# One product per edge chunk of an attention layer moved from VectorE to GpSimd

## What was changed

`spread` is no longer made by VectorE. GpSimd makes it, with the same operands and the same result, in the body of chunk c for chunk c+2, ahead of that body's gathers for chunk c+4 (and for chunks 0 and 1 after the first four rounds of gathers). It waits on a new semaphore that `paired` raises, and raises another, for which TensorE waits before it transposes the chunk, beside the semaphore that it waited for before. VectorE's own counter of finished steps has one step fewer.

```diff
--- before.py
+++ after.py
@@ -1469,7 +1469,7 @@
 
     s = names(m, "win_ready onehot_ready dst_psum added weights_psum weights_ready x_ready turned "
                  "turned_copied values_psum alpha_ready gated z_ready zs_ready mask_ready mask_psum max_ready exp_ready back_psum "
-                 "attended_ready summed staged chained turns sp_turns stored0 stored1 ld0 ld1 ld2 ld3 "
+                 "attended_ready summed staged chained turns sp_turns paired_ready spread_ready stored0 stored1 ld0 ld1 ld2 ld3 "
                  "yld0 yld1 yld2 yld3 yld4 yld5 yld6 yld7",
               "g0 g1 g2 g3")
     gathered, loaded = [s["g0"], s["g1"], s["g2"], s["g3"]], [s["ld0"], s["ld1"], s["ld2"], s["ld3"]]
@@ -1564,11 +1564,23 @@
                             out=xj[b][:, t, :], out_offset=None, in_=m.src_ext,
                             in_offset=IndirectOffsetOnAxis(ap=src_cols[b][:, t:t + 1], axis=0)).then_inc(gathered[b], 16)
 
+                def spread(c, b8, b2):
+
+                    pool.wait_ge(s["paired_ready"], c + 1)
+                    nc.gpsimd.tensor_tensor(
+                        xs[b2][:, :, 0:3, 0:S], xs[b2][:, :, 4, 0:S].unsqueeze(2).to_broadcast([P, TPC, 3, S]),
+                        ycol[b8][:].rearrange("p (t k) -> p t k", k=NY8)[:, :, 1:4].unsqueeze(3).to_broadcast([P, TPC, 3, S]),
+                        ALU.mult).then_inc(s["spread_ready"], 1)
+
                 for b in range(NB):
                     gather(b, 0, b)
+                for c in range(2):
+                    spread(c, c, c)
 
                 def body(i, j):
                     c = i * 8 + j
+                    if remaining(c) >= 2:
+                        spread(c + 2, (j + 2) % 8, j % 2)
                     if remaining(c) >= NB:
                         gather(c + NB, i * 2 + j // NB + 1, j % NB)
                 chunk_pairs(pool, body)
@@ -1708,8 +1720,9 @@
                     dve.wait_ge(s["weights_ready"], c * 2 + 2 + 2)
                     dve.wait_ge(s["added"], c * 2 + 2 + 2 * NB)
                     dve.wait_ge(y_loaded[b8], use8 * 16)
-                    return link.add(tt(xs[b2][:, :, 3:5, 0:S], msg[b2][:, :, 0:S].unsqueeze(2).to_broadcast([P, TPC, 2, S]),
-                                       weight[b2][:].rearrange("p t (j b) -> p t j b", b=P)[:, :, :, 0:S], ALU.mult))
+                    tt(xs[b2][:, :, 3:5, 0:S], msg[b2][:, :, 0:S].unsqueeze(2).to_broadcast([P, TPC, 2, S]),
+                       weight[b2][:].rearrange("p t (j b) -> p t j b", b=P)[:, :, :, 0:S], ALU.mult
+                       ).then_inc(s["paired_ready"], 1)
 
                 def crossed(b8, b2):
                     for j, k in ((0, 1), (1, 3), (2, 5)):
@@ -1717,10 +1730,6 @@
                                         msg[b2][:, :, S + j * V:S + (j + 3) * V].rearrange("p t (d c) -> p t d c", d=3),
                                         y_of(b8)[:, :, k:k + 3].unsqueeze(3).to_broadcast([P, TPC, 3, V]), ALU.mult))
                     return n
-
-                def spread(b8, b2):
-                    tt(xs[b2][:, :, 0:3, 0:S], xs[b2][:, :, 4, 0:S].unsqueeze(2).to_broadcast([P, TPC, 3, S]),
-                       y_of(b8)[:, :, 1:4].unsqueeze(3).to_broadcast([P, TPC, 3, S]), ALU.mult)
 
                 def differ(b2):
                     return link.add(tt(msg[b2][:, :, S + 6 * V:S + 9 * V].rearrange("p t (d c) -> p t d c", d=3),
@@ -1754,28 +1763,24 @@
                     find(c, c)
                 message(0, 0, 0, 0, 0)
                 message(0, 0, 0, 0, 1)
-                n1 = paired(0, 0, 1, 0)
+                paired(0, 0, 1, 0)
                 n2 = crossed(0, 0)
-                link.wait(n1)
-                spread(0, 0)
                 link.wait(n2)
                 differ(0)
                 link.wait(dots())
                 vectors(0)
                 message(1, 0, 1, 1, 0)
                 message(1, 0, 1, 1, 1)
-                n1 = paired(1, 1, 1, 1)
+                paired(1, 1, 1, 1)
                 dve.wait_ge(s["x_ready"], 1)
                 n2 = crossed(1, 1)
-                link.wait(n1)
-                spread(1, 1)
                 link.wait(n2)
                 differ(1)
                 dots()
                 message(2, 0, 2, 0, 0)
                 message(2, 0, 2, 0, 1)
                 prologue = link.n
-                each, ahead = 13, 6
+                each, ahead = 12, 5
 
                 def body(i, j):
                     c, left, b2 = i * 8 + j, remaining(i * 8 + j), j % 2
@@ -1809,7 +1814,7 @@
                     if left >= 3:
                         message(c + 3, u3, b3, (j + 1) % 2, 0)
                     if left >= 2:
-                        k1 = paired(c + 2, y2, u2, b2)
+                        paired(c + 2, y2, u2, b2)
                     dve.wait_ge(s["mask_psum"], c + 1)
                     n3 = link.add(red(top[:], p_mask, AX.X, ALU.max, negate=True))
                     ts(zz[:, :, V:96], zz[:, :, V:96], 0.5, 0.5, ALU.mult, ALU.add).then_inc(s["zs_ready"], 1)
@@ -1817,8 +1822,6 @@
                     ts(m.slot_top[:, bass.ds(c, 1)], top[:], BIG, None, ALU.min).then_inc(s["max_ready"], 1)
                     if left >= 2:
                         k2 = crossed(y2, b2)
-                        link.wait(k1)
-                        spread(y2, b2)
                     if left >= 4:
                         find(c + 4, (j + 4) % 8)
                     if left >= 3:
@@ -1921,6 +1924,7 @@
                     parts(c, 0, c, c % 2, 1)
                 turn_onehot(3, 3, 3, 1)
                 pe.wait_ge(s["x_ready"], 1)
+                pe.wait_ge(s["spread_ready"], 1)
                 for t in range(TPC):
                     turn_tile(TPC + t, t, 0, t % 2)
                     values(TPC + t, t)
@@ -1935,6 +1939,7 @@
                         parts(c + 3, use3, b3, next2, 0)
                     if left >= 1:
                         pe.wait_ge(s["x_ready"], c + 2)
+                        pe.wait_ge(s["spread_ready"], c + 2)
                         turn_tile(k, 0, next2, buf[0])
                         turn_tile(k + 1, 1, next2, buf[1])
 
```

## The computation

```python
def ref(node, rbf, rsh, gamma_s, ..., edge_index):       # x: 3125 nodes x 160, 100000 edges
    s, v = node[:, :CS], node[:, CS:].reshape(n, CV, 3)   # CS = 64, CV = 32
    s_n, v_n = _equiv_layernorm(s, v, gamma_s, beta_s, gamma_v)
    src, dst = (edge_index[0], edge_index[1])
    msg_s = (s_n @ Ws_src)[src] + (s_n @ Ws_dst)[dst]
    msg_v = einsum('ncx,cd->ndx', v_n, Wv_src)[src] + einsum('ncx,cd->ndx', v_n, Wv_dst)[dst]
    y0, y1 = (rsh[:, 0], rsh[:, 1:4])
    w1 = rbf @ W_rbf
    m1_s, m1_v = _cg_tp(msg_s, msg_v, y0, y1, w1[...], ...)
    a = (m1_s @ W_alpha).reshape(e, H, AS_)
    ...                                                   # leaky ReLU, softmax over the edges of a node
    val_s = m1_s @ Ws_val
    val_v = einsum('ecx,cd->edx', m1_v, Wv_val)
    ...                                                   # gate, second product, sums by dst

def _cg_tp(s, v, y0, y1, w_ss, w_sv, w_vs, w_vv0, w_vv1):
    out_s = concatenate([w_ss * s * y0[:, None], w_vv0 * (einsum('eci,ei->ec', v, y1) / SQRT3)], axis=-1)
    out_v = concatenate([(w_sv * s)[:, :, None] * y1[:, None, :],          # the product of the change
                         w_vs[..., None] * v * y0[:, None, None],
                         w_vv1[..., None] * (cross(v, y1[:, None, :]) / SQRT2)], axis=1)
    return (out_s, out_v)
```

## The kernel as it stood

| | before |
|---|---|
| median of 3 runs | 8258.15 us (8246.17 to 8281.54) |
| the profiled execution | 8260.95 us, span 8259.2 us |
| TensorE busy, of the span | 6473.1 us (78%) |
| VectorE busy | 5283.1 us (64%) |
| ScalarE busy | 2913.8 us (35%) |
| GpSimd busy | 4200.9 us (51%) |
| mean granted TensorE clock | 0.822 |

### One profiled run, no edit

One profiled execution on the slowest core, in us unless ns is written; L12 is line 12 of the kernel. 1 busy time (PEld: TensorE's weight loads), 2 busy tenths in 40 slices (PEclk: granted clock), 3 DMA queues, 4 the chain that ended last, 5 costly groups with the idle time before them and its releaser, 6 DMA issues. The chain is left out here.

```text
span 8259.2 us, 127662 instructions
## 1 busy us (share of the span) xinstructions
PE 6473.1 (78%) x33231; PEld 4779.9 (58%) x33231; DVE 5283.1 (64%) x11101; ACT 2913.8 (35%) x8245; POOL 4200.9 (51%) x3585
## 2 busy tenths in 40 slices
PE   5599999999958759999976999995555555548887
PEld 1488888888847625555552555554344444446776
DVE  2599999999963436666642666663343444438988
ACT  1366666666613314444422444442111111112222
POOL 0345444445442107777721777772188888880000
PEclk9999999999968859999965999996566666666766
DMA  0333333333327613333311333332366666650000
GB/s 35 122 84 85 86 85 84 86 85 86 87 71 198 189 43 67 68 68 68 68 50 53 71 71 71 71 71 52 117 88 88 89 88 88 89 78 15 11 10 15
DMA packets 525354, 629.70 MB, mean 76 GB/s; under 512 B 142514, under 2 KB 423834, under 8 KB 515410
## 3 DMA queue, kind: packets, MB, share of 16 engines
q0 software_dynamic: 256400, 324.13, 22.6%
q1 hardware_dynamic: 268738, 303.37, 12.1%
HBM read 411.09 MB, written 216.07 MB: 76 GB/s over the span
## 5 line engine op out<-in xcount | busy, mean ns | idle before, releaser
L305 POOL DMA_INDIRECT L_e_xj<-table,L_e_src_cols x1568 | 1597.4, 1019 | 977.0 <-ACT L_e_src_cols L245 526.1
L892 POOL DMA_INDIRECT by_src<-L_e_message,L_e_index x784 | 1242.6, 1585 | 409.6 <-DVE L_e_index L945 170.9
L406 PE MATMUL L_e_acc<-L_e_feat,L_e_onehot 128*128 128x384 f32 x3136 | 1215.5, 534 | 101.8 <-DVE L_e_feat L367 96.5
L956 PE MATMUL L_e_mixed<-L_e_same,L_e_weighted 128*120 128x128 f32 x1568 | 390.8, 428 | 734.7 <-DVE L_e_weighted L929 734.7
L406 PEld LDWEIGHTS L_e_acc<-L_e_feat,L_e_onehot 128*128 128x128 f32 x3136 | 607.2, 204 | 551.8 <-issue 268.3
L1563 POOL DMA_INDIRECT L_ae_xj<-src_ext,L_ae_src_cols x784 | 767.7, 979 | 241.1 <-issue 240.8
L956 PEld LDWEIGHTS L_e_mixed<-L_e_same,L_e_weighted 128*120 128x120 f32 x1568 | 331.3, 306 | 804.3 <-DVE L_e_weighted L929 804.3
L383 PEld LDWEIGHTS L_e_wgt<-L_cl_fc,L_e_hidden 64*128 64x128 f32 x3136 | 502.2, 188 | 321.6 <-issue 318.4
L1559 POOL DMA_INDIRECT L_ae_dst_win<-dst_ext,L_ae_win x196 | 217.3, 1109 | 798.4 <-DMA L_ae_scal<-in_a 652.6
L383 PE MATMUL L_e_wgt<-L_cl_fc,L_e_hidden 64*128 64x192 f32 x3136 | 618.6, 338 | 0.0
L1888 PEld LDWEIGHTS L_ae_ps_val<-L_al_val_v,L_ae_xT 128*128 128x128 f32 x4704 | 615.5, 194 | 0.0
(11 more groups left out here) (358 smaller groups left out, 14543.5 us busy)
## 6 DMA issues: line engine op xcount, KB each, us to landing
slots<-L_ae_stage SPq DMA_DIRECT2D x196, 320.0 KB, 3.0
L_ag_raw<-slots SPq DMA_DIRECT2D x49, 1280.0 KB
L_e_src_row<-in_src_rows SPq DMA_DIRECT2D x196, 256.0 KB, 3.6
L_e_xj<-table,L_e_src_cols POOLq DMA_INDIRECT x1568
L_e_window<-sums SPq DMA_DIRECT2D x196, 75.0 KB, 2.2
L_ae_xj<-src_ext,L_ae_src_cols POOLq DMA_INDIRECT x784
by_src<-L_e_message,L_e_index POOLq DMA_INDIRECT x784, 3.5
sums<-L_ut_tables SPq DMA_DIRECT2D x1, 10000.0 KB, 25.2
```

The costliest lines, as they stand in the source:

```text
L305: nc.gpsimd.indirect_dma_start(out=xj[b][:, t, :], out_offset=None, in_=table, in_offset=IndirectOffsetOnAxis(ap=src_cols[b][:, t:t + 1], ...
L406: mm = nc.tensor.matmul(acc[b2][:, 0:4 * MID], onehot[j % 2][:, t, :], feat[j % 2][:, t, :, :].rearrange("p k c -> p (k c)"), start=(j % G ...
L892: nc.gpsimd.indirect_dma_start(out=m.by_src[t], out_offset=IndirectOffsetOnAxis(ap=index[b][:, t:t + 1], axis=0), in_=message[b][:, t, :], ...
L956: mm = nc.tensor.matmul(mixed_ps[b % 2][0:KW, t * P:(t + 1) * P], weighted[b % 2][:, t, :, :].rearrange("p n k -> p (n k)"), same[b % 2][: ...
```

## Expected

TensorE and VectorE together were taken to bound the first layer's edge phase. Direction products 1.2 us later against 0.95 us saved gave plus 52 us over 196 chunks; forecast 8310 us, range 8200 to 8390.

## Measured

The edit cost 7.1% of the run time.

| | before | after |
|---|---|---|
| median | 8269.85 us (8246.17 to 8281.99, 4 runs) | 8855.72 us (8838.59 to 8861.36, 4 runs) |
| ratio, 95% interval | | 1.0709 (1.0677 to 1.0740) |
| profiled execution, span | 8259.2 us | 8853.2 us |
| pair product, first to last of the 196 chunks | 289.8 to 2296.8 us | 290.2 to 2886.4 us |
| a chunk (that stretch over 195) | 10.29 us | 13.31 us |

The kernel is 586 us slower, and the edge phase of the first layer alone is 589 us longer (2596.2 against 2007.0 us). The rest of the kernel took as long as before within some 5 us.

A forecast was written before the change was run, and what follows sets the result against it.

The forecast's parts named there:

- two engines that keep each other from SBUF: First layer's edge phase: GpSimd's product delays VectorE's three direction products by 1.2 us a chunk, if both cannot read SBUF.
- GpSimd has room at the product's place: GpSimd, idle for microseconds ahead of the gather at 1508.72, could run the product from 1505.92 until about 1507.9.
- The product's size: GpSimd's 768-element product: estimated at 1.9 us, three times a memset's 0.84 ns an element.
- the prediction's own sum: VectorE, per chunk: 1.2 us later against 0.95 us saved, given as plus 0.27 us, plus 52 us in all.
- The other side of the forecast: Both engines run freely, VectorE's saved 0.95 us shortens the cycle until TensorE binds: 8210 us; chance of faster 0.25.
- about half of 93 us: Gain expected if engines run freely; 93 us is the cap from TensorE's 23 idle us in 500, over 196 chunks.

## Looking back

### Why the prediction was wrong

**The main cause: a ring through GpSimd, the gathers' transfers, TensorE and VectorE.** The moved product of chunk c+2 was put on GpSimd ahead of the gathers of chunk c+4, and it waits for VectorE's pair product of chunk c+2 (`paired`, which makes its input). That pair product stands on VectorE behind the message addition of chunk c+3, which adds TensorE's result (the target part of the message) to the gathered rows and so needs that result, which needs the gathered rows of chunk c+3. So each round of gathers now starts only when the round before has landed and been used: 6.2 us of gathers, 2.6 us until TensorE starts, 1.5 us to the message, 1.25 us on VectorE, 1.7 us for the product, 13.3 us a chunk where 10.3 us were enough. 196 chunks of 3.0 us are about the 586 us (8855.72 against 8269.85, ratio 1.0709). With only the wait in that place and the product back on VectorE the kernel took 8820.96 us (ratio 1.0649); with the wait and no product on either engine 8717.36 us (ratio 1.0534); with the product on GpSimd but behind the gathers 8303.38 us (ratio 1.0036). Nearly all of the loss is the order's, not the work's. The forecast had the kernel slower, and it is slower, but that is luck: the forecast came from two engines that keep each other from SBUF, and that accounts for some 30 of the 586 us at most.

**The step that failed: that GpSimd has room at the product's place.** The prediction saw GpSimd idle for 3.85 us ahead of a gather at 1508.72 us, saw the pair product end at 1505.92 us, and put the product between. But an in-order engine's idle time is only usable by work whose input is there already at that point of its program. Counted from the start of the phase, the gather at 1508.72 us was that of chunk 120, and the pair product that of chunk 117; the program puts the product of 117 ahead of the gather of 119, which had started at 1498.63 us, 7.3 us before the pair product ended. GpSimd ran almost a whole chunk further ahead than the picture of one chunk suggested, and that lead is what kept the gathers off the path. TensorE used those rows 13.5 us after the gather's start (1512.10 us), where gathers and landing need about 8.3 us (6.26 and 2.06); so there were, as an estimate from these, some 5.2 us of lead to give, and the change asked for 9.0 (from 7.3 us ahead of the pair product's end to 1.7 us behind it). In means over the stretch TensorE now starts on the rows 4.3 us later behind that pair product (10.5 against 6.2 us), and 1.3 us came back behind TensorE's start (2.8 us to the end of the next pair product, where it was 4.0): the 3.0 us a chunk.

**Right in kind, but with another instruction and as the smaller effect: the two engines shut each other out.** The prediction held that VectorE's direction products (`crossed`, three of 128x384 elements) would be kept from SBUF by GpSimd's product, for 1.2 us a chunk against 0.953 us saved, plus 52 us in all (its own 1.2 less 0.95 is 0.25 us a chunk, 49 us). With the gathers put first, where the ring is cut, VectorE's 128x256 scalar operation took 1.328 us instead of 0.283 us and ended with the product: 1.05 us lost against 0.953 saved. The kernel was 0.36% (0.21% to 0.52%) slower, about 30 us. The hold accounts for 0.1 us a chunk, 19 us as an estimate, if all of it reached the time; that it is the cause of the 30 us was not isolated. The instruction that is held stands just ahead of the direction products; these took 547 ns each, where they took 551 before. In the changed kernel itself the effect is there but costs little, because VectorE mostly sits idle waiting for TensorE when the product runs: the mean of that scalar operation is 0.389 us, and only where it begins while the product runs (17 of the 135 chunks from 500 to 2300 us) is it held:

```profile
1449.64 1.48 POOL L1570 TENSOR_TENSOR L_ae_x<-L_ae_x,L_ae_ycol 128x768 f32<-128x768 f32 x1 [6.01 <-DVE L_ae_x L1723]
...
1450.06 1.21 DVE L1820 TENSOR_SCALAR L_ae_z<-L_ae_z 128x256 f32<-128x256 f32 x1
```

The Trainium skill, SBUF — State Buffer, section "Who interferes with whom", says that VectorE's scalar operations may use the pair of SBUF ports that GpSimd needs, and that whoever begins first holds it for the whole instruction. The trace agrees: 1.21 and 1.38 us, each ended within 0.15 us of the product's end. What the same section says of VectorE instructions with two SBUF inputs, on which the prediction leaned, no run here shows: with the product on GpSimd, ahead of the gathers or behind them, the scalar operation and the reduction just ahead of it, which reads PSUM, are the only ones that ran beside a product. The reduction kept its 0.29 us.

**The product's size.** Estimated at 1.9 us from a memset's 0.84 ns an element, measured at 1.476 us. With the measured size the prediction's own sum would have held VectorE for 0.7 us against 0.953 us saved, and would have come out as a gain; so that its sum pointed to slower rests on an estimate that was too high. In the ring the product is part of one link of five.

**The other side of the forecast was wrong too.** It had the kernel at 8210 us if the engines ran freely, from TensorE's 23 idle us in 500. With the product left out on both engines and no wait for it, the kernel took 8281.89 us, ratio 1.0018 (1.0001 to 1.0036): not faster at all. VectorE busy for 95% of a stretch was no limit there; with 8% less of it TensorE's 477 of 500 us stayed the same. Of TensorE's 82 idle us from 500 to 2300 us, 56 were waits for ScalarE's copies before and 55 without the product; the prediction said that some of them were, but it expected about half of 93 us back. In this kernel the offload had nothing to win in any place that was tried.

**What follows from the ring, and is read rather than isolated.** TensorE now idles for microseconds in every chunk, and its clock falls. Stretches of the changed kernel (us, busy time of PE, PEld, DVE, ACT, POOL, then the granted clock):

```profile
1457.00:1461.00 4.00, 0.47 (x2) 0.48 (x4) 1.43 (x5) 0.00 (x0) 0.60 (x1) 0.55 0.52 140
1461.00:1463.00 2.00, 2.00 (x11) 1.40 (x10) 0.58 (x2) 0.00 (x0) 0.00 (x0) 0.50 0.00 0
...
1465.00:1469.00 4.00, 4.00 (x36) 3.56 (x36) 2.88 (x9) 2.94 (x10) 3.25 (x4) 1.00 0.14 34
```

Ahead of the second of these stretches TensorE had waited for 4.76 us:

```profile
1460.53 0.73 PE L1872 MATMUL L_ae_ps_dst<-L_ae_dst_win,L_ae_onehotT 64*128 64x224 f32 x1 [4.76 <-DMA L_ae_xj<-src_ext,L_ae_src_cols]
```

Behind that wait TensorE runs at half clock (1.2 instead of 2.4 GHz): the target parts take 0.58 us each behind the first where they take 0.35 at full clock, and the eight transposes behind them 1.97 us where they take 1.09. The clock of the whole stretch from 1500 to 2000 us is 0.91 against 0.99 before. The target parts lie on the ring, so a slow turn lengthens it. Of the 135 turns from 500 to 2300 us, the 64 wholly at full clock took 12.5 us in the mean (median 12.25), the other 71 14.0 us. Of the 1.5 us between them, 1.05 lie between the last gather and TensorE's start, before the target parts run, and 0.5 between TensorE's start and the message. How the rest divides, with VectorE's stalls of up to 1.8 us about once in eight chunks (they were there before the change too), was not tried, nor why some rows come late.

### What to carry to other kernels

An engine that issues the loads early is worth its lead, not its idle time: before work is put into its program, find for the same chunk number when the work's input is ready and when the load behind it used to start. If the input comes later, the load is delayed by the difference, and if the input itself depends on the previous load, the whole pipeline closes into a ring whose length is the new period. Add up that ring, and put such work behind the loads rather than ahead of them; and leave out first what you want to move, since a kernel that is no faster without the work is not likely to be faster with it elsewhere.

### What the runs showed of the hardware

- A gather on GpSimd that follows a semaphore wait starts 1.0 to 1.1 us after the event that it waits for (means with the wait alone; from the pair product's end at 1507.06 to the gather at 1508.23 in one turn), but only 0.14 us after the end of a compute instruction in front of it. In both cases three further waits stand in between, and one or two steps of a counter. A bare wait in front of a gather is therefore not 1.5 us cheaper than a 1.48 us product, but 0.6 us.
- A 128x256 scalar operation of VectorE, in place in SBUF, takes 0.283 us alone and 1.33 us in the mean where GpSimd's elementwise product of 1.48 us began just before it; it ends about 0.15 us after the product. A reduction of VectorE that reads PSUM took 0.29 us beside the product as without it.
- From the end of the last gather's instruction to the start of the TensorE work that needs its rows there are 2.06 us (median over 134 chunks of the changed kernel). In the ring these count in full, beside the instruction's own 0.95 us.
